# Two scan stages joined into one block, with the turn and the place of the gates changed

### What is the reference?

```python
def _dir_scan(xT, w_seq):
    # out[0] = xT[0]; out[i] = relu(w_seq[i-1] * out[i-1] + xT[i])
    ...
def _forward(inp, weights, conv_w, conv_b):
    w_up, w_down, w_left, w_right = jax.nn.sigmoid(weights)
    ...
    uc = jnp.moveaxis(_dir_scan(xH, w_up[:-1]), 0, 2)
    dc = jnp.moveaxis(_dir_scan(xH[::-1], w_down[::-1][:-1])[::-1], 0, 2)
    ...
    lc = jnp.moveaxis(_dir_scan(xW, w_left.T[:-1]), 0, 3)
    rc = jnp.moveaxis(_dir_scan(xW[::-1], w_right.T[::-1][:-1])[::-1], 0, 3)
    ctx = jnp.concatenate([lc, rc, uc, dc], axis=1)
    out = jnp.einsum('bkhw,ck->bchw', ctx, conv_w) + conv_b[None, :, None, None]
    return jnp.maximum(out, 0.0)
...
x = x + _L2_conv_ref(_gn(x), L2_conv_coeff_real, L2_conv_coeff_imag, L2_conv_proj)
x = x + _L3_conv_ref(_gn(x), L3_conv_weights, L3_conv_conv_w, L3_conv_conv_b)
```

### Which lines change?

One block runs both scan stages, with tiles numbered g from 0 to 127. The mix banks, outputs and semaphores go on over the turn. At the turn DVE does the horizontal scans of tile 64 first, and the carries, which need the turned row, behind them; in tile 65 the horizontal `linear` scans also come first. The last three partial sums stay in SBUF and are not stored or loaded. In the first stage PE makes the gates of tile g+2 behind the second horizontal mix and `add_x`, ahead of `transform`; in the second stage they stay between `vertical` and the second mix. In the second stage ACT clamps two tiles ahead, as before.

```diff
@@ DVE @@
-                    dve.wait_ge(gates_ready, m + 1)
-                    carry_row(m, 0)
-                    linear(m, 0)
-                    linear(m, 1)
-                    carry_row(m, 1)
-                    clamping(m, 0)
-                    clamping(m, 1)
+                    dve.wait_ge(gates_ready, g + 1)
+                    if g == NT:
+                        linear(g, 0)
+                        linear(g, 1)
+                        edges(g)
+                        clamping(g, 0)
+                        carry_row(g, 0)
+                        carry_row(g, 1)
+                        clamping(g, 1)
+                    elif g == NT + 1:
+                        linear(g, 0)
+                        linear(g, 1)
+                        edges(g)
+                        carry_row(g, 0)
+                        clamping(g, 0)
+                        carry_row(g, 1)
+                        clamping(g, 1)
+                    else:
+                        carry_row(g, 0)
+                        linear(g, 0)
+                        linear(g, 1)
+                        carry_row(g, 1)
+                        if g == NT + 2:
+                            edges(g)
+                        clamping(g, 0)
+                        clamping(g, 1)
...
@@ PE, add_part @@
+                    if g < NT + KEPT:
+                        pe.wait_ge(z_done, tile(g) + 1)
+                        source = z(tile(g))
+                    else:
+                        pe.wait_ge(part_in[g % ND], 16 * ((g - NT - KEPT) // ND + 1))
+                        source = pt[g % ND]
...
@@ PE, the loop @@
-                for m in range(NT):
-                    horizontal(m, False)
-                    if m >= 1:
-                        vertical(m - 1)
-                    if m + 2 < NT:
-                        spread(m + 2)
-                    horizontal(m, True)
-                    if not last and m + LEAD < NT:
-                        add_x(m + LEAD)
-                        transform(m + LEAD)
-                    if last and m >= 1:
-                        add_part(m - 1)
...
+                for g in range(NG):
+                    horizontal(g, False)
+                    if g >= 1:
+                        vertical(g - 1)
+                    if last(g) and g + 2 < NG:
+                        spread(g + 2)
+                    horizontal(g, True)
+                    if g + LEAD < NT:
+                        add_x(g + LEAD)
+                    if not last(g):
+                        spread(g + 2)
+                    if g + LEAD < NT:
+                        transform(g + LEAD)
+                    if last(g - 1):
+                        add_part(g - 1)
...
@@ build @@
-        phase_scans(pg, "d", lines, gate_parts, stats3, part, part_stored, turn)
-        phase_scans(pg, "e", lines, gate_parts, stats3, part, part_stored, turn, out=out)
+        phase_scans(pg, lines, gate_parts, stats3, part, part_stored, turn, out)
```

More of the change, by code:

```diff
@@ L1485, in fetch, with phase_scans, last, tile @@
             sp.dma_start(dst, src).then_inc(self.parts.fetched, 16)
-def phase_scans(pg, name, lines, gate_parts, stats, part, part_stored, turn, out=None):
+def phase_scans(pg, lines, gate_parts, stats, part, part_stored, turn, out):
     nc = pg.nc
     pg.phase()
-    last = out is not None
     ND = 3
-    stored = pg.stored if last else part_stored
-    NZ = len(stored)
+    NG = 2 * NT
+    PZ = len(part_stored)
+    OZ = len(pg.stored)
     LEAD = 3
-    LAG = 4 if last else 2
-    SUM_LAG, SUMS = 4, RF
+    SUM_LAG = 4
     H2 = P // 2
+    KEPT = PZ
     GATE_BANKS = ((0, 1), (2, 3))
-    MIX_BANKS = (4, 5, 6, 7) if last else (4, 5)
+    PART_BANKS, OUT_BANKS = (4, 5), (6, 7, 4, 5)
     Y_BANKS = slice(6, 8)
[L1516 to L1521, removed]
-    xs = [lines.x(n) for n in range(NT)]
+    xs = [lines.x(n) for n in range(NT)]
+    def last(g):
+        return g >= NT
+    def tile(g):
+        return NG - 1 - g if last(g) else g
+    def order(g):
+        return (1, 0) if last(g) else (0, 1)
     def rows_of(t, n):
@@ L1535, in sb @@
         def sb(n, shape):
-            return mem.enter_context(nc.sbuf_tensor(name + n, shape, F32))
+            return mem.enter_context(nc.sbuf_tensor("s" + n, shape, F32))
         u, cu, cx, dx = ([sb(f"{n}{i}", [P, RF, W]) for i in range(ND)] for n in ("_u", "_cu", "_cx", "_dx"))
-        z = [sb(f"_z{i}", [P, RF, W]) for i in range(min(NZ, 4))]
+        pz = [sb(f"_z{i}", [P, RF, W])[:] for i in range(PZ)]
+        carry = [sb(f"_carry{i}", [P, W])[:] for i in range(2)]
+        sts = sb("_sts", [P, 3])
@@ L1539, in phase_scans @@
         wt = pg.conv_w
         parts_e = lines.all[:, lines.FRONT - GateParts.SIZE // 2:lines.FRONT].bitcast(BF16)
[L1541 to L1572, removed]
+        room = gate_parts.first[:].bitcast(F32)
@@ new lines, in phase_scans @@
+        pt = [lines.all[:, i * F:(i + 1) * F].rearrange("p (r w) -> p r w", r=RF) for i in range(ND)]
+        oz = [room[:, i * F:(i + 1) * F].rearrange("p (r w) -> p r w", r=RF) for i in range(OZ - PZ)]
+        oz += [pz[tile(NT + j) % PZ] for j in range(KEPT)]
+        sts_in, wt_done = pg.sem("sts_in"), pg.sem("wt_done")
+        y_done, x_ready, x_added = pg.sem("y_done"), pg.sem("x_ready"), pg.sem("x_added")
+        part_in = [pg.sem(f"part_in{i}") for i in range(ND)]
+        gates_ready = pg.sem("gates_ready")
@@ new lines, in phase_scans, with gate, mix_bank @@
+        carried, rows = pg.sem("carried"), pg.sem("rows")
+        lined, scans_done = pg.sem("lined"), pg.sem("scans_done")
+        edged, h_mixed = pg.sem("edged"), pg.sem("h_mixed")
+        clamped, mixed, z_done = pg.sem("clamped"), pg.sem("mixed"), pg.sem("z_done")
+        raised, summed = pg.sem("raised"), pg.sem("summed")
+        def gate(g, d):
+            return pg.ps[:, GATE_BANKS[g % 2][d]]
+        def mix_bank(g):
+            return pg.ps[:, OUT_BANKS[(g - NT) % 4] if last(g) else PART_BANKS[g % 2]]
@@ L1574, in phase_scans, with z, mixed_all, load_part @@
+        def z(g):
+            return oz[(g - NT) % OZ] if last(g) else pz[g % PZ]
+        def mixed_all(eng, g):
+            pg.wait(eng, mixed, 2 * g)
         pg.free_ended()
-        with nc.Block(name=name) as block:
+        with nc.Block(name="scans") as block:
             @block.sync
             def _(sp):
[L1578 to L1590, removed]
+                def load_part(g):
+                    sp.dma_start(flat(pt[g % ND]), rows_of(part, tile(g))).then_inc(part_in[g % ND], 16)
+                def store_part(g):
+                    sp.wait_ge(z_done, g + 1)
+                    sp.dma_start(rows_of(part, tile(g)), flat(z(g))).then_inc(part_stored[g % PZ], 16)
+                def store_out(g):
+                    j = g - NT
+                    sp.wait_ge(summed, RF * (j + 1))
+                    sp.dma_start(rows_of(out, tile(g)), flat(z(g))).then_inc(pg.stored[j % OZ], 16)
@@ L1591, in _ @@
                 for m in range(NT):
                     g = m // XG + lines.NX
-                    if not last and m % XG == 0 and lines.EARLY <= g < NT // XG:
+                    if m % XG == 0 and lines.EARLY <= g < NT // XG:
                         if g >= NT // XG - 2:
@@ L1596, in _ @@
                         lines.load(sp, g)
[L1597 to L1600, removed]
+                    if m == NT * 3 // 4:
                         sp.wait_ge(y_done, 2 * m)
@@ L1604, in _ @@
                             sp.dma_start(dst, src).then_inc(pg.gates_turned, 16)
[L1605 to L1614, removed]
@@ L1615, in _ @@
-                if last:
-                    for i in range(NZ):
-                        sp.wait_ge(stored[i], 16 * (-(-(NT - i) // NZ)))
+                    if 2 <= m < NT - KEPT + 2:
+                        store_part(m - 2)
+                sp.wait_ge(rows, NT * RF)
+                for h in range(2):
+                    sp.dma_start(turn[half(1 - h), :], u[(NT - 1) % ND][half(h), order(NT - 1)[-1], :]
+                                 ).then_inc(pg.turned, 16)
+                sp.wait_ge(y_done, 2 * NT)
@@ new lines, in _ @@
+                for i in range(PZ):
+                    sp.wait_ge(part_stored[i], 16 * (-(-(NT - KEPT - i) // PZ)))
+                for g in range(NT + KEPT, NT + KEPT + ND):
+                    load_part(g)
+                for g in range(NT, NG):
+                    if g >= NT + KEPT and g + ND < NG:
+                        mixed_all(sp, g + 1)
+                        load_part(g + ND)
+                    if g >= NT + SUM_LAG:
+                        store_out(g - SUM_LAG)
+                for g in range(NG - SUM_LAG, NG):
+                    store_out(g)
@@ L1619, in _, with carry_row @@
+                for i in range(OZ):
+                    sp.wait_ge(pg.stored[i], 16 * (-(-(NT - i) // OZ)))
             @block.vector
             def _(dve):
-                def carry_row(m, a):
```

(160 more changed lines are left out.)

110 lines of the change are left out of this document (56 added, 54 removed).

### What does the profiler show before the change?

One profiled execution on the slowest core, in us unless ns is written; L12 is line 12 of the kernel. 1 busy time (PEld: TensorE's weight loads), 2 busy tenths in 40 slices (PEclk: granted clock), 3 DMA queues, 4 the chain that ended last, 5 costly groups with the idle time before them and its releaser, 6 DMA issues. The chain is left out here.

```text
span 761.5 us, 14685 instructions; the slowest of 8 cores (750.8 to 761.5 us)
## 1 busy us (share of the span) xinstructions
PE 643.4 (84%) x5404; PEld 248.7 (33%) x5404; DVE 611.4 (80%) x1215; ACT 488.5 (64%) x799; POOL 313.3 (41%) x424
## 2 busy tenths in 40 slices
PE   2899557999988745678999999999979999999996
PEld 0345545333333215342333333333312222222221
DVE  2665516989998568628999999999959999999995
ACT  1233502168997865335776667776739988888887
POOL 0000100112122101003444444444428999999998
PEclk9888656788999877889999999999979999999999
DMA  8999341033439993852444443532224565565655
GB/s 233 279 281 302 130 160 49 0 103 118 111 116 262 309 300 122 277 154 88 145 167 156 157 176 140 182 124 84 85 90 132 176 182 175 172 189 168 180 180 180
DMA packets 72711, 126.30 MB, mean 166 GB/s; under 512 B 6080, under 2 KB 40640, under 8 KB 70464
## 3 DMA queue, kind: packets, MB, share of 16 engines
q1 hardware_dynamic: 72256, 125.36, 53.4%
q10 hardware_dynamic: 384, 0.00, 0.0%
HBM read 72.52 MB, written 52.69 MB: 164 GB/s over the span
## 5 line engine op out<-in xcount | busy, mean ns | idle before, releaser
L1685 POOL TENSOR_TENSOR d_u<-d_carry,images 128x256 f32<-128x256 f32 x112 | 81.4, 727 | 101.4 <-DVE d_carry L1633 101.4
L1685 POOL TENSOR_TENSOR e_u<-gate_parts,images 128x256 f32<-128x256 f32 x112 | 81.7, 729 | 23.7 <-DVE gate_parts L1633 16.0
L1810 ACT ACTIVATE e_cu<-e_u 64x512 f32<-64x512 f32 x128 | 80.4, 628 | 11.1 <-DMA e_sts<-s_stats 6.9
L1810 ACT ACTIVATE d_cu<-d_u 64x512 f32<-64x512 f32 x126 | 79.1, 628 | 3.1
L1650 DVE TENSOR_TENSOR_SCAN d_dx<-ps,d_cx 128x255 f32<-128x255 f32 x128 | 80.6, 671 | 0.0
L1650 DVE TENSOR_TENSOR_SCAN e_dx<-ps,e_cx 128x255 f32<-128x255 f32 x128 | 80.5, 669 | 0.0
L1748 PE MATMUL ps<-e_cx,conv_w 64*64 64x512 f32 x256 | 69.5, 614 | 1.7 <-DVE e_cx L1643 1.7
L1643 DVE TENSOR_TENSOR_SCAN d_cx<-ps,images 128x256 f32<-128x256 f32 x112 | 70.8, 673 | 0.0
L1643 DVE TENSOR_TENSOR_SCAN e_cx<-ps,images 128x256 f32<-128x256 f32 x112 | 70.6, 671 | 0.2 <-PE ps L1766 0.2
L1748 PE MATMUL ps<-e_dx,conv_n 64*64 64x512 f32 x256 | 69.7, 622 | 0.3 <-DVE e_dx L1650 0.2
L1758 PE MATMUL ps<-e_cu,conv_w 64*64 64x512 f32 x256 | 68.8, 608 | 0.4 <-ACT e_cu L1810 0.4
(11 more groups left out here) (216 smaller groups left out, 1271.2 us busy)
## 6 DMA issues: line engine op xcount, KB each, us to landing
images<-in_x SPq DMA_DIRECT2D x16, 1024.0 KB, 14.8
s_x<-images SPq DMA_DIRECT2D x16, 1024.0 KB, 8.8
s_part<-d_z SPq DMA_DIRECT2D x64, 256.0 KB, 2.0
images<-s_part SPq DMA_DIRECT2D x64, 256.0 KB, 2.9
images<-s_x SPq DMA_DIRECT2D x14, 1024.0 KB, 5.7
out<-e_z SPq DMA_DIRECT2D x44, 256.0 KB, 3.2
out<-gate_parts SPq DMA_DIRECT2D x20, 256.0 KB, 3.2
images<-in_L_real SPq DMA_DIRECT2D x8, 512.0 KB, 11.2
```

The costliest lines, as they stand in the source:

```text
L1685: op = nc.gpsimd.tensor_tensor(u[i][:, r, :], carry[at % 2], x, ALU.add)
L1810: op = nc.scalar.activation(flat(dst), flat(src), ACT.Relu)
```

### What were the times without the change?

| | us |
|---|---|
| median of 3 runs | 778.2 |
| the runs | 778.2, 779.02, 760.24 |
| the profiled execution | 763.35 |
| its span on the slowest core (core 4) | 761.5 |
| PE busy | 643.4 (84%) |
| DVE busy | 611.4 (80%) |
| ACT busy | 488.5 (64%) |
| POOL busy | 313.3 (41%) |

### What did the forecast say?

The prediction took TensorE (PE) to bound the first scan stage and VectorE (DVE) the second. Savings of 15 us there and 6 us at the turn, 21 us from 763.35 us, gave 742 us, range 734 to 756.

### What happened to the run time?

Change in run time: -3.0%.

The kernel got faster: the ratio to the kernel before is 0.970, with a 95% interval of 0.962 to 0.978. The four runs after the change are 735.73, 736.9, 761.88 and 763.38 us (median 749.39); four of before are 757.68, 760.24, 778.2 and 779.02 us (median 769.22). In both kernels the two longer runs had the cores of a die at a lower TensorE clock, and the ratio leaves them out.

The account below looks back on a forecast made before the run.

Parts of the forecast that it names:

- What bounds the first stage: First scan stage: PE sets the pace at 3.26 us a tile; DVE's floor, as in the second stage, is 2.98 us.
- What the moved gates bring: First stage, gates between add_x and transform: 0.19 to 0.28 us a tile saved over some 60 tiles, taken as 15 us.
- Gates 1 us later do no harm: First stage: gates come about 1 us later, but PE makes them two tiles ahead, leaving each DVE tile its whole period.
- The strongest case to the other side: Later gates tie DVE and PE into a serial loop, 0.3 us more wait in 60 tiles: 775 us; held unlikely.
- The turn: Between the scan stages: DVE's hole of 8.3 us shrinks to 2 us for first carries waiting for GpSimd; 6 us saved.
- The turn, what the scans cover: At the turn: horizontal scans need nothing from the turned row, so in one block they cover its transfer.
- The turn, what lay on the path: At the turn: the kept partial sums and their saved transfers lie off the path; no gain counted.
- The sum: Whole kernel: 21 us taken from the profiled 763.35 us gives 742 us; second stage and tail keep their length.

### Why was the prediction right, and where a step was off?

The main cause of the measured outcome is TensorE's period in the first scan stage. Moving the gates alone took the stretch of both scan stages from 406.4 to 389.8 us, 16.6 of the 21.7 us of the whole change; joining the two blocks alone gave 6.3 us (400.1 us). The first stage by itself fell from 206.5 to 191.1 us, with the gates moved alone as with the whole change, because the steady period fell from 3.28 to 2.98 us a tile.

- **What bounds the first stage.** The prediction said that PE sets 3.26 us a tile and that DVE's floor of 2.98 us lies below. It holds: after the change DVE does 252 instructions in 125 us, 2.98 us a tile, the whole stage takes 191.1 us, 64 times 2.98, and it is PE's weight loads that wait for DVE, 18.1 of 100 us.
- **What the moved gates bring.** Forecast 0.19 to 0.28 us a tile over some 60 tiles, 11 to 17 us, taken as 15. Measured 15.4 us in the stage (206.5 to 191.1 us). That the 15 fits so well is in part luck: the fall was 0.30 us a tile, above the forecast's upper end of 0.28, but in 53 tiles and not 60, for the first eleven had run at DVE's pace or near it before. The lower end was the idle time that the profile gives before transform, 0.19 us; the true cost of that join was 0.37 us, as the spacing of the matmul starts shows (0.80 us where two pairs in a row take 0.43 us). The gates placed into the join cost 1.06 us with it, against 1.34 us apart. That it is the join and not a later place was shown with the gates behind transform: just as late, but outside the join, with which the stage took 208.1 us, more than before. The Trainium skill, "TensorEngine Tiling (Array Packing)", section "Key Properties", says: "Changing tiling mode (not just tile) drains the TensorE". The rows agree: the gates use a 96x128 array and their neighbours 64x64 tiles, and a change between them takes 0.53 or 0.54 us from start to start, where two pairs of one shape start 0.43 us apart. Each tile still has two such changes, but by these sums one of them now falls together with the wait of transform for add_x, and between vertical and the second mix none is left.
- **Gates 1 us later do no harm.** The strongest case to the other side, a serial loop of DVE and PE with 775 us, did not come: DVE has no wait for the gates between 400 and 500 us after the change.
- **The turn.** Forecast: 8.3 us of hole, 2 us left, 6 us saved. Measured: 2.2 us of waits are left, and the part from the turn on fell from 199.6 to 193.8 us on core 0, 5.8 us. The size was right, but two reasons given for it were off.
- **The turn, what the scans cover.** The forecast let the horizontal scans, taken first, cover the transfer of the turned row. With the carry first instead, the stretch grew by only 0.75 us in the median, and by about 0.1 us on the one core that kept its full clock (384.8 us). The scans cover 1.8 of the 2.5 us of that wait, but DVE then gives 1.5 us back to GpSimd, because the carries stand one right behind the other; the 2 us were forecast for GpSimd alone, and 0.7 of the 2.2 us are the turned row's.
- **The turn, what lay on the path.** The forecast put the kept partial sums off the path. Before the change the transfer stood in SyncE's queue behind the stores of the last partial sums, was issued 5.1 us after DVE's last scan and landed 8.0 us after it; with the last three sums kept it is issued 0.3 us before that scan ends and lands 2.4 us after it, 2.0 us (the median) from issue to landing both times. What brings the 6 us is therefore two things together: DVE no longer waits 7.27 us for the end of the block, and the row no longer waits for the stores. How the 6 us divide between the two stays open, for all kernels with one block also keep the sums.
- **One coupling was missed.** The two parts were added as if independent. With the gates moved alone the hole at the turn was already 6.5 instead of 8.4 us on core 0, since PE lags less behind DVE at the end of the block. So the parts overlap by 1.2 us (16.6 + 6.3 against 21.7 us).
- **The sum.** 742 us was forecast from the profiled 763.35 us; the profiled execution after took 735.73 us. 21 us were forecast for the scans and 21.7 us measured there. The 6 us beyond come from the base: the slowest core of the profiled execution before began its scans 7.5 us later than that of the one after, in code that the change leaves alone, and 763.35 us is 4.4 us above the mean of the two shorter runs before, 759.0 us.

### What carries over to other kernels?

When an engine sets the pace and stands in each round before an instruction that waits for its own engine's result, put independent work of the same engine into that place. Here that work also needs another shape of the array, and gates and join together took 1.06 us where they took 1.34 us apart. The gain ends at the floor of the next engine, here DVE's 2.98 us a tile. Measure such a join by the spacing of the starts around it and not by the idle time that the profile prints: here it was 0.37 us and not 0.19. And at a seam between two stages look first at what the block boundary holds up and at what stands ahead of the crossing transfer in its queue: taking away both brought 6 us, reordering DVE's instructions right behind them 0.1 us at full clock and 0.75 us in the median.

### What did the runs show of the hardware that was not expected?

Behind a hole of a few us TensorE's clock can fall, and the cost shows about 10 us later, as a wait of another engine. The windows of core 0 with the gates moved alone, which still has the boundary (530 to 536 us is the hole), and then of the kernel after:

```profile
530.00:536.00 6.00, 2.47 (x10) 0.54 (x11) 0.12 (x3) 1.84 (x4) 0.00 (x0) 1.00 0.31 111
536.00:546.00 10.00, 8.55 (x33) 2.23 (x33) 9.37 (x19) 2.51 (x4) 4.50 (x7) 0.66 0.24 79
```

```profile
530.00:536.00 6.00, 4.49 (x24) 0.90 (x16) 4.42 (x10) 2.52 (x5) 1.84 (x3) 1.00 0.48 154
536.00:546.00 10.00, 8.74 (x56) 2.29 (x54) 9.38 (x22) 6.69 (x11) 4.53 (x7) 1.00 0.00 0
```

With PE busy 2.47 of 6 us in the hole, the granted clock in the 10 us behind it is 0.66 of full speed, partly at the 1.2 GHz level, and PE gets through 33 matmuls in 8.55 us of busy time. With PE busy 4.49 of 6 us the clock stays at the 2.4 GHz level and 56 matmuls take 8.74 us. DVE was busy 9.37 and 9.38 us in both. But with PE behind, DVE then stands, with the gates moved alone, right behind that window (L1766 adds the partial sum):

```profile
546.12 1.27 DVE L1643 TENSOR_TENSOR_SCAN e_cx<-ps,images 128x256 f32<-128x256 f32 x2 [0.42 <-PE ps L1766]
```

From 5 to 15 us behind DVE's last scan of the first stage, cores 1 and 7 of this kernel had clocks of 0.50 to 0.54 and waited 0.70 us there; cores 4 and 6, at 0.73 to 0.78 in the last 5 of these us, did not wait. This is most of the spread of the second part in the table, 198.0 to 198.8 us here and 199.6 to 200.5 us before. With the block joined and the horizontal scans first every core kept 1.00 there, and the parts agree within 0.2 us. A hole of like size does not always lower the clock: with the carry first, PE was busy 2.33 of 5 us around the wait on core 0 and 2.43 of 5 us on core 3, and the 5 us behind had 0.66 on one and 1.00 on the other.
